# Moving flags, norm scaling and some distance terms from VectorE to ScalarE in an interference stage, with its last transfers in another order

### Which function is being tuned?

```python
R = einsum('bnd,ned->bne', attn_r, int_Wr) - einsum('bnd,ned->bne', attn_i, int_Wi)
I = einsum('bnd,ned->bne', attn_r, int_Wi) + einsum('bnd,ned->bne', attn_i, int_Wr)   # N = 4 tokens, D = 512
phase = arctan2(Ii * Rj - Ri * Ij, Ri * Rj + Ii * Ij)       # for each pair of tokens i, j
f = cos(phase) * strength[..., None]
sup_r = einsum('bijd,bjd->bd', f, R);  sup_i = einsum('bijd,bjd->bd', f, I)
norm = sqrt(sum(sup_r ** 2 + sup_i ** 2, -1) + 1e-08)
sup_r = sup_r / norm;  sup_i = sup_i / norm
mr = sup_r @ meas_Mr.T - sup_i @ meas_Mi.T
mi = sup_r @ meas_Mi.T + sup_i @ meas_Mr.T
amp = sqrt(mr ** 2 + mi ** 2)
out = gelu(layernorm(amp @ post_W.T + post_b))              # then a small tower: relu, relu, one output
```

### What was edited?

The zero flags are made on ScalarE by a sign and an add of one, instead of one compare on VectorE; the square root follows them in ScalarE's list. The scaling by the norm moves to ScalarE for tiles 0 to 5. The distance-2 terms of the sums, four multiply-adds per half on VectorE, become four scaled copies on ScalarE into the free half of `pp` and one wide add on VectorE; the last tile keeps them on VectorE. In SyncE's list the spill stores move from a tile's first to its third token, the last two stores behind the loads of the measurement, `sup_d` gets a layout by halves so that one transfer fetches a plane for four tiles, the measurement planes are loaded one by one between the products of the last two tokens, and each measurement product waits for its own two planes.

```diff
-HALF_STEPS = 19
+HALF_STEPS = 16
...
             def store_sup(t, par):
                 sp.wait_ge(sup_sum, t + 1)
-                sp.dma_start(sup_d[bass.ds(t, 1), :, :, :, :].rearrange("o p e k b -> (o p) (e k b)"),
-                             st2[:, par, :, :, :].rearrange("p e k b -> p (e k b)")).then_inc(sup_out[par], 16)
-
-            def load_sup(hf, t, e):
                 cols = slice(t % BT * P, t % BT * P + P)
-                sp.dma_start(sup_T[hf][e][:, :, cols], sup_d[t, :, e, :, :]).then_inc(sup_in[hf], 16)
+                sp.dma_start(sup_d[t // BT][:, :, cols], st2[:, par, :, :, :].rearrange("p e k b -> p (e k) b")).then_inc(sup_out[par], 16)
+
+            def load_sup(e):
+                sp.dma_start(sup_T[0][e], sup_d[0][:, e * KD:e * KD + KD, :]).then_inc(sup_in[e], 16)
...
-                    if g == N * T - 2 and p:
-
-                        product_done(g, p)
-                        if p == 1:
+                    if g == N * T - 2:
+                        if p == 0:
                             for i in range(2):
                                 sp.wait_ge(sup_out[i], 16 + 2 * 16)
-                        for s in range(BT):
-                            load_sup(0, s, (None, 2, 0)[p])
+                            load_plane(fixed_w[0], N, 0, meas_in[0])
+                        else:
+
+                            product_done(g, p)
+                            load_sup((2, 0)[p - 1])
+                            if p == 1:
+                                load_plane(fixed_w[2], N, 2, meas_in[2])
                 if g + 2 < N * T:
                     load_at((g + 2) // N, (g + 2) % N)
-                if n == 0 and t >= 3:
+                if n == 2 and 3 <= t < T - 1:
                     store_sup(t - 3, (t - 3) % 2)
-                if g == N * T - 3:
-                    for p in range(3):
-                        load_plane(fixed_w[p], N, p, fin_in["meas"])
+            load_plane(fixed_w[1], N, 1, meas_in[1])
+            product_done(N * T - 1, 0)
+            load_sup(1)
             sp.dma_start(postb, post_b.to_broadcast((P, D))).then_inc(fin_in["postb"], 16)
 
-            product_done(N * T - 1, 0)
-            for s in range(BT):
-                load_sup(0, s, 1)
-
-            store_sup(SPILL - 1, (SPILL - 1) % 2)
+            for t in range(BT, SPILL):
+                store_sup(t, t % 2)
...
-            for t in range(BT, SPILL):
-                for e in range(3):
-                    load_sup(1, t, e)
+            for e in range(3):
+                sp.dma_start(sup_T[1][e][:, :, 0:2 * P], sup_d[1][:, e * KD:e * KD + KD, 0:2 * P]).then_inc(sup_rest, 16)
...
-            def root(t, n):
-                act.wait_ge(m_step, t * 8 + 2 * n + 2)
+            def root(t, n, par):
+                act.wait_ge(m_step, t * N + n + 1)
+
+                act.activation(zr[:, par, n, :], mm[:, n % 2, :], ACT.Sign, bias=tiny[:, :], scale=-1.0).then_inc(zr_sign, 1)
+                act.wait_ge(zr_sign, t * N + n + 1)
+                act.activation(zr[:, par, n, :], zr[:, par, n, :], ACT.Identity, bias=one[:, :]).then_inc(zr_done, 1)
                 act.activation(mm[:, n % 2, :], mm[:, n % 2, :], ACT.Sqrt).then_inc(rt_done, 1)
...
+            def norm_scale(t, par):
+                act.wait_ge(nrm_b, t + 1)
+                act.activation(sup_t[par][:, :, :], sup_t[par][:, :, :], ACT.Copy, scale=norm[:, 3, par:par + 1]).then_inc(nrm_c, 1)
...
+                for j in range(N):
+                    i = (j + 2) % N
+
+                    act.activation(pp[:, j, 1, :], pp[:, PAIR[min(i, j), max(i, j)], 0, :], ACT.Copy,
+                                   scale=st(i, j)).then_inc(g_first, 1)
...
-                root(t, 2)
+                if past:
+                    norm_scale(t - 2, par)
+                root(t, 2, par)
...
-                dve.wait_ge(m_step, t * 8 + 2 * n + 1)
-                dve.tensor_scalar(zr[:, par, n, :], mm[:, n % 2, :], TINY, None, ALU.is_le).then_inc(m_step, 1)
...
+                def term(j, d):
+                    i = (j + d) % N
+                    return dve.scalar_tensor_tensor(out=g_t[:, j, :], in0=pair(i, j), scalar=st(i, j), in1=g_t[:, j, :],
+                                                    op0=ALU.mult, op1=ALU.add)
...
-                for d in range(2, N):
+                for j in range(N):
+                    dve.wait_ge(g_first, terms + j + 1)
+                    term(j, 3).then_inc(sup_step, 1)
+                if own:
                     for j in range(N):
-                        i = (j + d) % N
-                        f = pp[:, PAIR[min(i, j), max(i, j)], 0, :]
-                        if d == 2:
-                            dve.wait_ge(g_first, (t * 2 + hf) * N + j + 1)
-                        else:
-                            dve.wait_ge(sup_step, base + 4 * d - 3 + j)
-                        dve.scalar_tensor_tensor(out=g_t[:, j, :], in0=f, scalar=st(i, j), in1=g_t[:, j, :],
-                                                 op0=ALU.mult, op1=ALU.add).then_inc(sup_step, 1)
+                        dve.wait_ge(sup_step, base + 9 + j)
+                        term(j, 2).then_inc(g_first if j < N - 1 else sup_step, 1)
+                    dve.wait_ge(g_first, terms + TERMS - 1)
+                else:
+                    dve.wait_ge(g_first, terms + TERMS)
+                    dve.wait_ge(sup_step, base + 12)
+                    dve.tensor_tensor(g_t[:, :, :], g_t[:, :, :], pp[:, 0:N, 1, :], ALU.add).then_inc(sup_step, 1)
...
-                dve.wait_ge(nrm_b, t * 2 + 1)
-                dve.tensor_scalar(sup_t[par][:, :, :], sup_t[par][:, :, :], norm[:, 3, par:par + 1], None, ALU.mult).then_inc(nrm_b, 1)
+                if isinstance(t, int) and t >= T - 2:
+                    dve.wait_ge(nrm_b, t + 1)
+                    dve.tensor_scalar(sup_t[par][:, :, :], sup_t[par][:, :, :], norm[:, 3, par:par + 1], None, ALU.mult).then_inc(nrm_c, 1)
...
             def second(c, piece, x, hf):
                 w = slice(c * P, c * P + P)
+                if piece == 0:
+                    pe.wait_ge(sup_in[0], 16)
+                    pe.wait_ge(meas_in[2], 16)
...
-                pe.wait_ge(sup_in[hf], (4, 2)[hf] * 3 * 16)
+                if hf:
+                    pe.wait_ge(sup_rest, 3 * 16)
+                elif piece == 0:
+                    pe.wait_ge(sup_in[2], 16)
+                    pe.wait_ge(meas_in[0], 16)
...
                     pe.wait_ge(sq_done, 4 * T)
+                    pe.wait_ge(sup_in[1], 16)
+                    pe.wait_ge(meas_in[1], 16)
...
-            pe.wait_ge(fin_in["meas"], 48)
             measure(0, 0, 0)
...
-    sup_d = nc.dram_tensor("sup_d", (T, P, 3, KD, P), F32).ap()
+    sup_d = nc.dram_tensor("sup_d", (HALVES, P, 3 * KD, HB), F32).ap()
```

More of the change, by code:

```diff
@@ L41 @@
 TINY = 2.0 ** -126
+TERMS = 2 * N
 U_ENC1 = HC * KX * 512 // UNIT
@@ L100, in build @@
         strength = sb("strength", [P, T, N * N], F32)
+        one = sb("one", [P, 1], F32)
+        tiny = sb("tiny", [P, 1], F32)
         strm = ctx.enter_context(ExitStack())
@@ L271, in build @@
         sup_out = [sem(f"sup_out{i}") for i in range(2)]
-        sup_in = [sem(f"sup_in{i}") for i in range(2)]
+        sup_in = [sem(f"sup_in{i}") for i in range(3)]
+        sup_rest = sem("sup_rest")
+        meas_in = [sem(f"meas_in{i}") for i in range(3)]
         nrm_sq = sem("nrm_sq")
@@ L276, in build @@
         nrm_b = sem("nrm_b")
+        nrm_c = sem("nrm_c")
+        one_set = sem("one_set")
+        zr_sign = sem("zr_sign")
+        zr_done = sem("zr_done")
         st_mm = sem("st_mm")
         st_evac = sem("st_evac")
-        fin_in = {x: sem(f"{x}_in") for x in ("meas", "post", "postb", "topz", "part0", "part1", "top2")}
+        fin_in = {x: sem(f"{x}_in") for x in ("post", "postb", "topz", "part0", "part1", "top2")}
         prep_in = sem("prep_in")
@@ L818, in evac_z @@
                 if not (now and t == 0 and n < 2):
-                    act.wait_ge(m_step, t * 8 + 2 * n - 3)
+                    act.wait_ge(m_step, t * N + n - 1)
                 if n == 1 and not (now and t < 2):
@@ L867, in sup_tile @@
                 keep_z(t, 1)
-                root(t, 0)
+                root(t, 0, par)
                 evac_z(t, par, 1)
@@ L874, in sup_tile @@
                     norm_root(t - 2, par)
-                root(t, 1)
+                root(t, 1, par)
                 evac_z(t, par, 2)
                 keep_z(t, 3)
-                root(t, 2)
+                if past:
+                    norm_scale(t - 2, par)
+                root(t, 2, par)
                 evac_z(t, par, 3)
@@ L885, in sup_tile @@
                     evac_sup(t - 2, par)
-                root(t, 3)
+                root(t, 3, par)
+            act.wait_ge(one_set, 2)
             keep_z(0, 0)
@@ L1144, in _ @@
             dve.memset(gel[0][:, :], 0.0).then_inc(warm, 1)
+            dve.memset(one[:, :], 1.0).then_inc(one_set, 1)
```

(39 more changed lines are left out.)

### What does the profiler show before the change?

How to read it: one execution, slowest core, us unless ns; L and a number is a source line. 1 busy time by engine, 2 the same in 40 slices (tenths; PEclk the granted TensorE clock), 3 DMA queues, 4 the chain that set the end, 5 groups by cost and what they waited for, 6 DMA issues and landing times.

```text
span 2985.0 us, 34835 instructions
## 1 busy us (share of the span) xinstructions
PE 2940.2 (99%) x12926; PEld 2252.7 (75%) x12926; DVE 1291.1 (43%) x1705; ACT 1080.8 (36%) x1369; POOL 1046.7 (35%) x526
## 2 busy tenths in 40 slices
PE   9999999999999999999999999999999999999898
PEld 7888888878888788887888888878888854444353
DVE  3131000320002200123028888884454429999972
ACT  2132111332112211124248878764333323333332
POOL 4444444455444344444542122143424430111110
PEclk9999999999999999999999999999999999999999
DMA  5323333354333333334521001023646397776620
GB/s 178 103 94 123 122 114 96 105 153 140 110 106 102 110 123 116 102 99 130 163 96 57 29 32 53 28 92 109 221 141 208 97 316 247 270 268 271 222 78 0
DMA packets 178258, 389.81 MB, mean 131 GB/s; under 512 B 12913, under 2 KB 104305, under 8 KB 167922
## 3 DMA queue, kind: packets, MB, share of 16 engines
q1 hardware_dynamic: 138018, 362.08, 36.3%
q10 hardware_dynamic: 39120, 26.38, 2.7%
q0 software_dynamic: 1024, 0.07, 0.1%
HBM read 327.13 MB, written 61.35 MB: 130 GB/s over the span
## 4 chain that ended last, share of the span: by engine, by line
PE 90%; DVE 6%; issue 2%; ACT 1%; DMA 1%; POOL 0%; DVEq 0%; POOLq 0%; ACTq 0%
PE ps L327 25%; PE ps L328 25%; PE ps L329 25%; PE ps L1830 4%; PE ps L1822 2%; PE ps L1758 2%; PE ps L1835 1%; DVE mm L1363 1%; PE ps L1886 1%; PE ps L1941 1%; PE ps L1901 1%; DVE hT_hi L1140 1%; PE ps L1861 1%; PE ps L1914 1%; DVE hT_lo L1142 1%
## 5 line engine op out<-in xcount | busy, mean ns | idle before, releaser
L1007 POOL TENSOR_TENSOR w_lo<-raw,w_hi 128x1024 fp32r<-128x1024 f32 x272 | 654.7, 2407 | 834.6 <-ACT w_hi L590 721.9
L590 ACT ACTIVATE w_hi<-raw 128x1024 fp32r<-128x1024 f32 x224 | 237.5, 1060 | 928.6 <-PE ps L329 924.3
L327 PE MATMUL ps<-hT_hi,w_lo 128*128 128x512 f32 x1024 | 404.5, 395 | 8.9 <-DVE hT_lo L1142 4.9
L327 PE MATMUL ps<-w_hi,x_lo 128*128 128x512 f32 x1024 | 399.1, 390 | 2.7 <-POOL w_lo L1007 2.7
L329 PE MATMUL ps<-w_hi,x_hi 128*128 128x512 f32 x1024 | 399.1, 390 | 0.0
L328 PE MATMUL ps<-w_lo,x_hi 128*128 128x512 f32 x1024 | 398.9, 390 | 0.0
L329 PE MATMUL ps<-hT_hi,w_hi 128*128 128x512 f32 x1024 | 398.7, 389 | 0.0
L328 PE MATMUL ps<-hT_lo,w_hi 128*128 128x512 f32 x1024 | 398.7, 389 | 0.0
L1197 DVE TENSOR_SCALAR stage<-ps,colt 128x512 f32<-128x512 f32 x64 | 48.1, 751 | 607.2 <-PE ps L329 596.9
L1164 DVE TENSOR_TENSOR h<-ps,b1row 128x512 f32<-128x512 f32 x64 | 39.8, 683 | 618.3 <-PE ps L329 618.3
L327 PEld LDWEIGHTS ps<-hT_hi,w_lo 128*128 128x128 f32 x1024 | 192.3, 188 | 54.4 <-DVE hT_lo L1142 12.3
(11 more groups left out here) (192 smaller groups left out, 5141.3 us busy)
## 6 DMA issues: line engine op xcount, KB each, us to landing
raw<-in_w_units SPq DMA_DIRECT2D x272, 512.0 KB, 3.5
int_b<-int_c SPq DMA_DIRECT2D x38, 1024.0 KB, 5.9
raw<-s_T SPq DMA_DIRECT2D x64, 512.0 KB, 4.5
at_t<-at_T SPq DMA_DIRECT2D x32, 768.0 KB, 6.9
int_b<-in_int_w SPq DMA_DIRECT2D x19, 1024.0 KB, 6.1
s_T<-stage ACTq DMA_DIRECT2D x64, 256.0 KB, 2.3
at_T<-out_st SPq DMA_DIRECT2D x64, 256.0 KB, 4.7
int_a<-int_c SPq DMA_DIRECT2D x14, 1024.0 KB, 6.7
```

Source lines behind the costliest of these rows:

```text
L327: pe.matmul(out, ll, rh, start=start, stop=False)
L590: act.activation(w_hi[u_slot(u, static)][:, :], raw[static % RAW][:, :], ACT.Identity).then_inc(hi_done, 1)
L1007: pool.tensor_tensor(lo, raw[slot][:, :].rearrange("p (k b) -> p k b", k=2) if len(lo.shape) == 3 else raw[slot][:, :], hi.bitcast(F32), A ...
```

### How long did it take before?

| what | value |
|---|---|
| median of 3 runs | 2986.57 us (2985.9 to 2988.28) |
| profiled execution, its own time | 2986.78 us |
| its span | 2985.0 us |
| TensorE busy over the span | 2940.2 us (99%) |
| VectorE, ScalarE, GpSimd busy over the span | 1291.1, 1080.8, 1046.7 us |
| stretch 2602 to 2735 us (133 us): TensorE, VectorE, ScalarE, GpSimd busy | 132.89, 131.40, 52.18, 22.52 us |
| stretch 2803 to 2868 us (65 us): TensorE, VectorE, ScalarE busy | 59.93, 64.38, 17.01 us |
| TensorE idle before line 1835, for ScalarE's `kept`, 2400 to 2985 us | 1.4 us, once |
| VectorE norm scaling L1461, 128x1024 | 753 ns each |
| VectorE add L1436, 128x1024 | 1226 ns each |
| ScalarE: four distance-1 terms L857; one root L827, 128x512; squares L833, 128x1024 | 2.08 us; 629 ns; 1058 ns |
| first eight measurement matmuls L1886, and the next eight of that line | 5.83 us, 3.43 us |
| magnitude of the last tile's last token: squares end, VectorE starts | 2804.04 us, 2811.05 us |

### What was predicted before the run?

The prediction took TensorE to set the end, so only its idle and slow time counted: 2.2, 5.1, 2.4 and 1.4 us, together 11.1, of which it took 9.3. It forecast 2977.3 us, between 2974.3 and 2982.0.

### Did it help?

About level: a run takes 0.38% less time than it did.

| what | before | after |
|---|---|---|
| median | 2986.55 us (2984.17 to 2988.28, 6 runs) | 2975.74 us (2974.24 to 2976.1, 6 runs) |
| ratio, 95% interval | | 0.9962 (0.9952 to 0.9973) |
| span of the profiled execution | 2985.0 us | 2974.3 us |
| first measurement matmul starts | 2808.07 us | 2798.65 us |
| VectorE starts the last tile's last magnitude | 2811.05 us | 2800.06 us |

The change took 10.8 us off. The gain is all in the interference stage and where it meets the measurement: that stage starts within 0.4 us of the same time in both traces (2408.42 and 2408.79 us), the first measurement matmul is 9.4 us earlier, the second product of the measurement 11.65 us, and the end of the span 10.7 us.

What follows compares the result with a forecast made beforehand.

Steps and rivals of the forecast that it cites:

- The step that divided the gain between the two halves: Before and at the measurement's start: new transfer order removes 2.2, 5.1 and 2.4 us; VectorE's relief removes 1.4 us.
- The step that the gain stays only if VectorE moves forward as well: In the measurement: VectorE is busy throughout, so earlier TensorE work keeps its gain only if VectorE also moves forward.
- The sum: TensorE's idle and slow time up to the measurement's start: 2.2, 5.1, 2.4 and 1.4, together 11.1 us; 9.3 taken.
- One term: First eight measurement matmuls after the pause: 5.83 us instead of 3.43, so 2.4 us of slow matmuls should go.
- follow by roughly 10 us: Last tile: VectorE starts the magnitudes 7 us after their squares, so it can move forward by roughly 10 us.
- The work: Interference stage, per tile: VectorE loses about 3.3 us, perhaps 3 after overlap, reaching some 47.7; ScalarE gains 10 at most.
- The danger named: Interference stage: VectorE waits 2 us per half tile for ScalarE's terms; tile 51.7 us, time about 2993; slower 0.07.

### Why was the prediction right, and where its reasons were not?

The measured time, 2975.74 us, lies in the forecast range, 2974.3 to 2982.0 us, 1.6 us under the forecast 2977.3.

**The main cause.** VectorE was slower than TensorE (50.72 against 48.94 us a tile) and began the last tile's last magnitude 7.0 us after the squares for it had ended; the relief, the work moved from VectorE to ScalarE, brought its need under TensorE's pace (47.4 us), and it began that magnitude 11.0 us earlier. With the relief alone, the transfers being those of before, the kernel took 2979.0 us against 2987.22; with the transfers alone it took 2986.97, no gain that can be measured (ratio 1.000, 0.9991 to 1.0009).

**The step that divided the gain between the two halves was wrong.** The prediction gave the new order of the transfers the waits of 2.2 us (last weight plane) and 5.1 us (first measurement product) and the 2.4 us of slow matmuls behind them, and gave the relief only 1.4 us for the kept plane. The relief alone removed the 1.4, the 2.2, about 3.5 of the 5.1 and the slow matmuls. The new order alone also removed the 2.2 and the 5.1, but the time did not fall. In the kernel before, SyncE's list stood at a spill store until 2772.73 us, for a sum at the end of a chain VectorE, GpSimd; with the relief alone the same store left at 2763.43 us. So a list of transfers in order handed VectorE's lag on to loads that have nothing to do with it. As both halves were changed together, the wrong division did not show in the forecast time; that much was luck.

**The step that the gain stays only if VectorE moves forward as well was right, and is the heart of it.** With the transfers alone TensorE began the measurement 7.4 us earlier (2800.66 instead of 2808.07 us) and stood still five products later for 7.52 us until VectorE's first sum, then took 5.74 us for eight matmuls that take 3.60 us in the same view elsewhere. A wait had turned into another one of the same size.

**The sum.** Of 11.1 us of idle and slow time 9.3 were taken, and 10.8 us came. One term was a little too large: from start to start the first eight measurement matmuls took 5.67 us and the next eight 3.43, so 2.2 us were lost and not 2.4. The prediction let VectorE follow by roughly 10 us without working it out; it followed by 11.0 (its last magnitude from 2811.05 to 2800.06 us), 4.1 us because the squares ended earlier (2804.04 to 2799.92 us) and 6.9 because it now starts 0.14 us after them instead of 7.0. The work was priced well: 47.7 us forecast for VectorE's tile, 47.4 found; at most 10 us more for ScalarE, 9.2 found (77.21 - 52.18 us in 133 us, 2.72 tiles).

**The danger named was there, but small.** The prediction feared that waits for ScalarE's scaled terms, 2 us in each half tile, would make VectorE slower than before. VectorE does wait for them in both halves, 0.43 and 1.14 us, but its tile still comes to TensorE's 48.94 us: the waits fill only the time by which it is now the faster one.

**How much relief was needed.** With the zero flags back on VectorE its tile took 49.27 us, still more than TensorE's, and the kernel 2978.28 us; TensorE then waited 1.38 and 1.16 us for VectorE's sums in the measurement. More than half of the relief in work (1.9 of 3.3 us a tile) was undone, but of the 1.78 us by which VectorE's tile had become shorter 1.45 were left, and so were 8.9 us of gain. So the gain followed VectorE's pace, and not the work saved. The traces agree, though the intervals of the times (0.996 to 0.9982, and 0.9952 to 0.9973 for the whole change) overlap.

**What the transfers add.** The medians of the relief alone and of the whole change differ by 3.3 us, but come from two comparisons. The traces, one of each kernel, tell more: TensorE's first matmuls of the interference stage and its first with the weights `post_W`, behind most of the measurement, in the kernel before, with the transfers alone, with the relief alone and with both (timeline, TensorE):

```profile
2408.42 3.67 PE L1822 MATMUL ps<-int_a,at_t 128*128 128x512 f32 x8 [1.66 <-ACT out_im L785]
2867.86 7.03 PE L1914 MATMUL ps<-z_t,int_b 128*128 128x512 f32 x16
```

```profile
2408.71 3.67 PE L1822 MATMUL ps<-int_a,at_t 128*128 128x512 f32 x8 [1.66 <-ACT out_im L785]
2868.04 7.03 PE L1923 MATMUL ps<-z_t,int_b 128*128 128x512 f32 x16
```

```profile
2408.38 3.67 PE L1857 MATMUL ps<-int_a,at_t 128*128 128x512 f32 x8 [1.66 <-ACT out_im L792]
2857.58 7.03 PE L1949 MATMUL ps<-z_t,int_b 128*128 128x512 f32 x16
```

```profile
2408.79 3.67 PE L1857 MATMUL ps<-int_a,at_t 128*128 128x512 f32 x8 [1.66 <-ACT out_im L792]
2856.62 7.03 PE L1958 MATMUL ps<-z_t,int_b 128*128 128x512 f32 x16
```

From the one to the other it takes 459.4, 459.3, 449.2 and 447.8 us. So the transfers add 1.4 us on top of the relief's 10.2, which fits the 1.55 us of wait before the measurement that the relief alone leaves. Most of the rest of the 3.3 us is, in these traces, a slow stretch near the end with the relief alone (32 matmuls in 15.83 instead of 13.97 us), far behind the transfers. What brings that stretch on stays open.

The Trainium skill's page "ScalarE: Activation LUTs" (What ACT_TABLE_LOAD costs) says that a one-per-partition operand adds about 93 ns to an activation. The trace after agrees: over 128x512 the sign and the add of one that now make the flags, each with such a bias, take 715 and 722 ns, the square root without one 614. The page also says, under "Table sets", that a change of table set costs a load and that cheap functions (it names relu, copy, identity and abs) are in every set. Here the new signs and adds among the roots and squares brought no load: there are four of 1283 ns after 2400 us in both traces.

### What carries over to other kernels?

Where one engine is always busy and another needs a few per cent more time per tile than it (here 50.72 against 48.94 us), compare the two periods before looking at the waits: buffers hid the lag here, and it came out later as waits that name a transfer. A wait for a transfer should be followed one step further, to what held the list that issued it. And a stall taken away ahead of a stage in which a late engine has its say is worth at most that stage's slack. Here VectorE's sums were ready 0.9 to 3.3 us before the product that waits for them, and taking away 2.2 and 5.1 us of stall in front of them gained nothing measurable.

### What did the runs show of the hardware?

A pause of TensorE can cost more than its length. Windows of the kernel before, of the transfers alone, of the relief alone and of the kernel after, in that order (stretch, us, then busy time with counts of TensorE, weight loads, VectorE, ScalarE, GpSimd, then granted clock as a share of full speed, DMA share, GB/s):

```profile
2803.00:2808.00 5.00, 0.00 (x0) 0.00 (x0) 4.93 (x5) 1.08 (x3) 0.05 (x1) 0.76 0.91 243
2808.00:2814.00 6.00, 5.93 (x9) 2.60 (x10) 5.97 (x8) 3.70 (x8) 2.31 (x1) 0.63 0.01 3
```

```profile
2818.00:2825.50 7.50, 0.00 (x0) 0.00 (x0) 7.40 (x6) 1.64 (x4) 3.57 (x2) 0.82 0.08 24
2825.50:2831.50 6.00, 5.99 (x9) 2.62 (x10) 5.97 (x9) 1.22 (x2) 0.00 (x0) 0.65 0.97 328
```

```profile
2798.00:2804.00 6.00, 4.45 (x14) 2.09 (x13) 4.88 (x7) 6.00 (x13) 0.91 (x1) 1.00 0.24 58
...
2947.00:2965.00 18.00, 15.83 (x32) 6.75 (x32) 2.77 (x4) 3.42 (x5) 0.00 (x0) 0.88 0.00 0
```

```profile
2946.00:2962.00 16.00, 13.97 (x32) 6.00 (x32) 2.77 (x4) 3.29 (x5) 0.00 (x0) 1.00 0.00 0
```

After 5.1 and 7.5 us of idle TensorE the granted clock of the next 6 us averaged 0.63 and 0.65, a mix of the 1.2 and the 2.4 GHz level, and eight matmuls took 5.83 and 5.74 us; after the 1.55 us of the relief alone it was 1.00, and they took 3.67. What had not been expected is in the last two windows: the same 32 matmuls of the tower, after the same row of short matmuls with waits between them, ran at a mean clock of 0.88 with the relief alone and 1.00 in the kernel after, 1.86 us apart. With the flags back on VectorE they ran at 0.88 too (15.70 us), in the kernel before and with the transfers alone at 1.00, so the slow stretch does not follow the transfers. Whether the moved work has a part in it, and what its cause is, one trace of each kernel does not show.
